# ScalarE gathers eight tiles row by row with plain DMAs, beside GpSimd's indirect gathers

## The diff under test

ScalarE now brings in the last tile (`ACT_TILE`) of four groups (12, 23, 34 and 45) in layer 1 and again in the destination stage; GpSimd leaves those tiles out. The node numbers of these tiles are turned from a column into a row by a transpose on TensorE, multiplied by 48, and kept in `act_at`. In each group's step ScalarE loads four of them at a time into registers and issues a plain DMA of one row of 192 bytes for each, twelve rows in a step; the 512 rows of a stage are through after 43 of its 49 steps. VectorE waits for both kinds of gather where a group has such a tile. GpSimd spreads its remaining gathers of tiles evenly over the steps as before.

```diff
--- before.py
+++ after.py
@@ -22,6 +22,11 @@
 DENSE_AHEAD = 3
 AHEAD1, AHEAD3 = 14, 8
 PIECE = CHUNK * D // 3
+
+ACT_FIRST, ACT_EVERY, ACT_TILE, LOADS = 12, 11, GT - 1, 4
+ACT_PER_STEP = 12
+ACT_GROUPS = list(range(ACT_FIRST, NG, ACT_EVERY))
+NACT = len(ACT_GROUPS)
 
 
 def gnn_kernel(nc, x, ids, dst_rows, ew, ea, w, b, w1, b1, w2, b2, out):
@@ -69,6 +74,8 @@
         dst_col = sb("dst_col", [P, NT])
         offset = sb("offset", [P, NT])
         row_all = sb("row_all", [P, NT], i32)
+        act_cols = sb("act_cols", [P, NACT, 2])
+        act_at = sb("act_at", [2 * NACT, P], i32)
         lines_i = sb("lines_i", [NG, GE], i32)
         lines = sb("lines", [NG, GE])
 
@@ -106,6 +113,8 @@
         bias_loaded, ids_loaded, lines_loaded = sem("bias_loaded"), sem("ids_loaded"), sem("lines_loaded")
         weights_loaded, consts_loaded, ea_loaded = sem("weights_loaded"), sem("consts_loaded"), sem("ea_loaded")
         bias_filled, filled, out_spare_filled = sem("bias_filled"), sem("filled"), sem("out_spare_filled")
+        act_cols_ready, act_rows_turned, act_at_ready = sem("act_cols_ready"), sem("act_rows_turned"), sem("act_at_ready")
+        act_gathered = sems("act_gathered", 2 * NACT)
         step = sem("step")
         consts_ready = sem("consts_ready")
         gathered = sems("gathered", IN_FLIGHT)
@@ -129,6 +138,18 @@
         def wait_dense_stored(eng, stored):
             for s in range(DENSE_SLOTS):
                 eng.wait_ge(stored[s], 16 * len(range(s, NC, DENSE_SLOTS)))
+
+        def on_act(phase, g):
+            return phase != 1 and g in ACT_GROUPS
+
+        def pool_tiles(phase, g):
+            return GT - on_act(phase, g)
+
+        def act_slot(phase, g):
+            return ACT_GROUPS.index(g) * 2 + phase // 2
+
+        def gathered_until(seq):
+            return 16 * sum(pool_tiles(*divmod(q, NG)) for q in range(seq % IN_FLIGHT, seq + 1, IN_FLIGHT))
 
         dense_at = [1 + c * (NG - 3) // NC for c in range(NC)]
 
@@ -202,14 +223,15 @@
                     pool.indirect_dma_start(to, bass.IndirectOffsetOnAxis(ap=row_all[:, i:i + 1], axis=0),
                                             tot_all[:, i, :], None, compute_op=ALU.add).then_inc(added, 16)
 
-            def interleaved(gather_tile, ahead, to, added, base, first_add):
-                done = ahead * GT
-                for i in range(done):
+            def interleaved(phase, gather_tile, ahead, to, added, base, first_add):
+                mine = [g * GT + t for g in range(NG) for t in range(pool_tiles(phase, g))]
+                first = done = ahead * GT
+                for i in mine[:first]:
                     gather_tile(i)
                 first_add()
                 for g in range(NG):
-                    upto = min(NT, ahead * GT + (NT - ahead * GT) * (g + 1) // (NG - 2))
-                    for i in range(done, upto):
+                    upto = min(len(mine), first + (len(mine) - first) * (g + 1) // (NG - 2))
+                    for i in mine[done:upto]:
                         gather_tile(i)
                     done = upto
                     add(to, g, added, base)
@@ -220,7 +242,7 @@
                 pool.wait_ge(filled, 16 * (NC + 1))
                 pool.wait_ge(row_ready, 1)
 
-            interleaved(gather_x, AHEAD1, agg, added1, 0, agg_filled)
+            interleaved(0, gather_x, AHEAD1, agg, added1, 0, agg_filled)
             pool.wait_ge(added1, 16 * NT)
             for i in range(NT):
                 gather_agg(i)
@@ -230,7 +252,7 @@
                 pool.wait_ge(out_spare_filled, 16)
                 wait_dense_stored(pool, out_stored)
 
-            interleaved(gather_x1, AHEAD3, out, added2, NG, out_begun)
+            interleaved(2, gather_x1, AHEAD3, out, added2, NG, out_begun)
 
         @block.vector
         def _(dve):
@@ -257,19 +279,24 @@
             passed(nc.vector.transpose(counted[:, :], count[:, 0:32]))
             passed(nc.vector.tensor_tensor(place[:, :], counted[:, 0:1], quarter[:, :], ALU.add))
             nc.vector.tensor_scalar(ident[:, :], count[:, 0:P], place[:, :], None, ALU.is_equal).then_inc(consts_ready, 1)
+            dve.wait_ge(ids_loaded, 16)
+            nc.vector.tensor_copy(act_cols[:, :, :], ids_all[:, ACT_FIRST::ACT_EVERY, :, ACT_TILE]).then_inc(act_cols_ready, 1)
+            dve.wait_ge(act_rows_turned, 1)
+            nc.vector.tensor_scalar(act_at[:, :], ps_hid[0:2 * NACT, 0:P], float(D), None, ALU.mult).then_inc(act_at_ready, 1)
             dve.wait_ge(lines_loaded, 16)
             nc.vector.tensor_copy(lines[:, :], lines_i[:, :]).then_inc(consts_ready, 1)
             for t in range(GT):
                 passed(nc.vector.tensor_scalar(spare[:, t:t + 1], place[:, :], float(NPAD + t * P), None, ALU.add),
                        nc.vector.tensor_scalar(earlier[t][:, :], count[:, 0:(t + 1) * P], float(-t * P), place[:, :], ALU.add, ALU.is_lt))
-            dve.wait_ge(ids_loaded, 16)
             passed(nc.vector.tensor_copy(dst_col[:, :].rearrange("p (g t) -> p g t", t=GT), ids_all[:, :, 1, :]))
             passed(nc.vector.tensor_tensor(offset[:, :].rearrange("p (g t) -> p g t", t=GT), dst_col[:, :].rearrange("p (g t) -> p g t", t=GT),
                                            spare[:, :].unsqueeze(1).broadcast_to([P, NG, GT]), ALU.subtract))
             dve.wait_ge(weights_loaded, 32)
 
             def wait_gathered(seq):
-                dve.wait_ge(gathered[seq % IN_FLIGHT], 16 * GT * (seq // IN_FLIGHT + 1))
+                dve.wait_ge(gathered[seq % IN_FLIGHT], gathered_until(seq))
+                if on_act(*divmod(seq, NG)):
+                    dve.wait_ge(act_gathered[act_slot(*divmod(seq, NG))], 16 * P)
 
             def centre(seq, rows):
                 passed(nc.vector.tensor_reduce(total[:, :], rows, AX.X, ALU.add))
@@ -383,9 +410,22 @@
                 nc.scalar.activation(tot_all[:, tiles_of(n % NG), :], ps_out[n % 2][:, 0:GT * D].rearrange("p (t d) -> p t d", d=D),
                                      ACT.Copy).then_inc(tot_ready, 1)
 
+            def gather_rows(phase, g0, source, columns):
+                for row in range(g0 * ACT_PER_STEP, min((g0 + 1) * ACT_PER_STEP, NACT * P), LOADS):
+                    k, p = divmod(row, P)
+                    q, i = act_slot(phase, ACT_GROUPS[k]), ACT_GROUPS[k] * GT + ACT_TILE
+                    _, starts = nc.values_load_multi_w_load_instructions(
+                        act_at[q:q + 1, p:p + LOADS], engines=[mybir.EngineType.Activation],
+                        skip_runtime_bounds_check_because="a node's id times D, and every table has a row for it")
+                    for r, start in enumerate(starts):
+                        act.dma_start(cat[p + r:p + r + 1, i, columns], source[bass.ds(start, D)].rearrange("(a d) -> a d", a=1))\
+                            .then_inc(act_gathered[q], 16)
+
+            act.wait_ge(act_at_ready, 1)
             square(0)
             root(0)
             for g in range(NG):
+                gather_rows(0, g, x.rearrange("n d -> (n d)"), to_src)
                 sums(g, ps_sum[g % 2])
                 totals(g)
                 if g + 1 < NG:
@@ -414,6 +454,7 @@
                 seq = 2 * NG + g
                 square(seq)
                 root(seq)
+                gather_rows(2, g, x1.rearrange("n d -> (n d)"), to_dst)
                 act.wait_ge(transposed, g + 1)
                 wait(act, hidden, g - 1)
                 nc.scalar.activation(catT[:, g % 2, :], ps_catT[:, :], ACT.Copy).then_inc(catT_ready, 1)
@@ -429,6 +470,9 @@
 
         @block.tensor
         def _(pe):
+            pe.wait_ge(consts_ready, 2)
+            pe.wait_ge(act_cols_ready, 1)
+            nc.tensor.transpose(ps_hid[0:2 * NACT, 0:P], act_cols[:, :, :].rearrange("p g k -> p (g k)"), ident[:, :]).then_inc(act_rows_turned, 1)
             pe.wait_ge(consts_ready, 3)
 
             def tile(t, width=P):
```

## The computation

```python
h = jnp.maximum(_layernorm(x, axis=-1), 0.0)
x = x + relu(segment_sum(adj_vals[:, None] * (h @ w)[src], dst) + b)      # layer 1
h = jnp.maximum(_layernorm(x, axis=-1), 0.0)
tmp = jnp.concatenate([h[dst], h[src], edge_attr], axis=1)
msg = jax.nn.relu(tmp @ W1 + b1) @ W2 + b2
x = x + segment_sum(msg, dst)                                             # layer 2
```

## Baseline

| | |
|---|---|
| median of 3 runs | 1516.58 us (1514.45 to 1517.34) |
| the profiled execution | 1516.1 us, span 1514.0 us |
| GpSimd (POOL) busy | 1183.2 us, 78% |
| TensorE (PE) busy | 831.1 us, 55% |
| VectorE (DVE) busy | 674.7 us, 45% |
| ScalarE (ACT) busy | 272.8 us, 18% |
| granted TensorE clock, mean | 0.723 |
| chain that ended last | POOL 52%, DMA 16%, issue 15%, PE 10% |

### One profiled run, no edit

How to read it: one execution, slowest core, us unless ns; L and a number is a source line. 1 busy time by engine, 2 the same in 40 slices (tenths; PEclk the granted TensorE clock), 3 DMA queues, 4 the chain that set the end, 5 groups by cost and what they waited for, 6 DMA issues and landing times.

```text
span 1514.0 us, 9050 instructions
## 1 busy us (share of the span) xinstructions
PE 831.1 (55%) x2254; PEld 311.1 (21%) x2254; DVE 674.7 (45%) x1870; ACT 272.8 (18%) x674; POOL 1183.2 (78%) x984
## 2 busy tenths in 40 slices
PE   4777764655454654100000058988868687675783
PEld 1222221211111211000000023333323233232231
DVE  6677744354434354155555544444323233233321
ACT  1111111101001101022223212222212122121210
POOL 6788888888888888677777777888888888888774
PEclk9999877767666767555555558888777677777777
DMA  9722222222222222489999811222222222222221
GB/s 352 227 24 23 23 20 21 19 21 21 18 20 21 18 21 18 123 321 363 347 345 354 315 21 17 16 16 16 16 16 16 16 15 16 16 16 16 15 14 9
DMA packets 122764, 125.04 MB, mean 83 GB/s; under 512 B 94695, under 2 KB 104743, under 8 KB 122712
## 3 DMA queue, kind: packets, MB, share of 16 engines
q0 software_dynamic: 75264, 24.15, 19.1%
q1 hardware_dynamic: 47448, 100.31, 18.3%
HBM read 56.75 MB, written 67.63 MB: 82 GB/s over the span
## 4 chain that ended last, share of the span: by engine, by line
POOL 52%; DMA 16%; issue 15%; PE 10%; DVE 3%; ACT 2%; POOLq 0%; SPq 0%; DVEq 0%
POOL agg L202 16%; POOL cat L186 12%; POOL out_rows L202 12%; POOL agg_src L186 11%; DMA agg<-work,row_all 8%; PE bank L446 6%; DMA out_rows<-work,row_all 6%; PE bank L440 1%; DVE work L293 1%; PE bank L495 1%; PE bank L487 1%; DMA cat<-x,ids_all 1%; DMA agg_src<-agg,ids_all 1%; ACT hidT L424 1%; DVE var L281 0%
## 5 line engine op out<-in xcount | busy, mean ns | idle before, releaser
L446 PE MATMUL bank<-work,wh 128*48 128x512 f32 x392 | 258.3, 822 | 255.3 <-DVE wh L288 255.3
L202 POOL DMA_INDIRECT out_rows<-work,row_all x196 | 307.5, 1569 | 74.2 <-issue 57.3
L202 POOL DMA_INDIRECT agg<-work,row_all x196 | 307.2, 1568 | 63.8 <-issue 59.2
L293 DVE TENSOR_SCALAR work<-bank,dst_col 128x512 f32<-128x512 f32 x392 | 266.6, 743 | 77.7 <-PE bank L446 77.7
L275 DVE TENSOR_REDUCE total<-cat 128x4 f32<-128x192 f32 x98 | 34.3, 350 | 503.1 <-DMA cat<-x,ids_all 273.5
L440 PE MATMUL bank<-lines,ident 49*128 49x512 f32 x196 | 113.9, 664 | 257.0 <-DVE work L321 248.8
L446 PE MATMUL bank<-work,msg 128*48 128x512 f32 x392 | 252.0, 802 | 0.4 <-DVE msg L347 0.4
L186 POOL DMA_INDIRECT cat<-in_x,ids_all x196 | 191.7, 978 | 63.8 <-issue 48.2
L186 POOL DMA_INDIRECT cat<-x,ids_all x196 | 190.5, 972 | 59.7 <-issue 46.9
L186 POOL DMA_INDIRECT agg_src<-agg,ids_all x196 | 186.0, 949 | 61.2 <-issue 59.1
L379 ACT ACTIVATE sumT<-bank 48x512 f32<-48x512 f32 x98 | 57.9, 591 | 523.9 <-PE bank L446 523.9
(11 more groups left out here) (42 smaller groups left out, 625.6 us busy)
## 6 DMA issues: line engine op xcount, KB each, us to landing
agg<-bias_rows SPq DMA_DIRECT2D x28, 672.0 KB, 12.9
work<-in_x SPq DMA_DIRECT2D x28, 672.0 KB, 7.4
work<-agg SPq DMA_DIRECT2D x28, 672.0 KB, 9.0
x<-work SPq DMA_DIRECT2D x28, 672.0 KB, 4.0
out_rows<-work SPq DMA_DIRECT2D x28, 672.0 KB, 5.5
cat<-in_x,ids_all POOLq DMA_INDIRECT x196, 2.5
cat<-in_ea SPq DMA_DIRECT2D x49, 64.0 KB, 2.1
agg<-work,row_all POOLq DMA_INDIRECT x196, 3.1
```

Of the source, the lines that this page charges most:

```text
L202: pool.indirect_dma_start(to, bass.IndirectOffsetOnAxis(ap=row_all[:, i:i + 1], axis=0), tot_all[:, i, :], None, compute_op=ALU.add).then_ ...
L293: last = nc.vector.tensor_scalar(same[:, g % 2, t, :], ps_dst[g % 2][:, :], dst_col[:, g * GT + t:g * GT + t + 1], None, ALU.is_equal)
L446: last = nc.tensor.matmul(bank[0:D, :], left[:, g % 2, t, :], same[:, g % 2, t, :], start=t == 0, stop=t == GT - 1)
```

## Timing with the edit

New time over old: 1.0065, so slower.

The changed kernel takes 1526.3 us (median of 3 runs, 1525.41 to 1527.62) against 1516.6 us before: 9.7 us or 0.65% slower, ratio 1.0065 with a 95% interval of 1.0047 to 1.0083.

What follows compares the result with a forecast made beforehand. GpSimd was taken to bound layer 1 (11.3 us a step) and the destination stage (12.0 us); eight gathers fewer at 1.27 us save 10.2 us, ScalarE's added rows staying hidden, giving 1507 us, range 1502 to 1540.

Steps and rivals of the forecast that it cites:

- the sign: Whole kernel: predicted faster, 1507 us, with chances faster 0.58, within 0.2% 0.07, slower 0.35.
- the overlap of the dear first issues: First 60 us: ScalarE's issues are dear (1.27 us on SyncE during the fill), but the first add comes only at some 80 us.
- A gather taken off GpSimd saves 1.27 us: Layer 1 and destination stage: four gathers leave GpSimd's queue in each, 8 x 1.27 = 10.2 us less in all.
- The same 5.1 us in the destination stage: Destination stage: four gathers fewer on GpSimd at 1.27 us each, saved in full because its queue sets the end.
- the tail: End of a stage: the work behind GpSimd's last gather stays as it is, so the saved gathers count in full.
- A row's steady price: ScalarE, each step with twelve rows: 0.35 us per issue and at most as much for load and address, 5 to 8 us.
- The forecast way to slower: Both stages: rows cost 0.8 us or more, ScalarE's loop becomes 13 us, adds wait; about 1590 us at worst; slower 0.35.
- the 1540 us that became the end of the range: The way to slower in one stage only: ScalarE's loop outlasts GpSimd's there, 43 steps losing about 1 us each, less 10.
- The forecast size: Whole kernel: 10.2 us less from eight gathers taken off GpSimd, four in each of two stages, giving 1507 us.

## Review

### Why the prediction was wrong

It forecast 1507 us, faster, and the kernel took 1526.3 us instead of 1516.6 us. The range up to 1540 us held the time; the sign was wrong.

**The main cause.** The kernel is slower because ScalarE issues the rows of layer 1's first two steps while the 28 large DMAs that fill the table of sums (`agg` in DRAM) occupy the DMA engines (busy share 1.00 between 20 and 60 us). Twelve rows then take 13.6 and 13.9 us instead of 6.2 us. ScalarE falls behind, VectorE centres its groups (takes the mean off their rows) later, and GpSimd's gathers of groups 11 to 14, each of which waits for the centring of the group eight before it, stand still for 16.8 us more than before. GpSimd sets the pace of the whole stage, so its first add, and all behind it, comes 16.9 us later (95.13 instead of 78.26 us). The gathers taken off it give back 5.2 us in layer 1 and 2.2 us in the destination stage, less than half. Four runs show the links of this. With the fill held back until step 6, twelve rows took 6.2 to 6.5 us from the start and those four gathers waited no longer than usual (ScalarE also began 4.2 us sooner there; with an equal start I estimate a wait of 0.9 us). With fifteen semaphores for layer 1's gathers instead of eight, the rows of the first steps were as slow as ever, the first add began at 78.34 us, and the kernel took 1510.4 us, ratio 0.9959 to the kernel before (0.9945 to 0.9973). With the same number of rows begun at step 3 it took 1511.7 us, ratio 0.9969 (0.9958 to 0.9981). With no rows in layer 1 it took 1515.1 us, and the loss was gone.

**The step that failed: the overlap of the dear first issues, "the issues are dear, but the first add comes only at some 80 us".** The prediction read from SyncE's fill that an issue costs about 1.27 us under load, and then let the cost go because the first add was far away. It looked for the consumer of ScalarE's work among the adds. But GpSimd's gathers depend on it too, through the ring of eight semaphores that lets a gather go out only when the group eight before it is centred, and the lead at the start is 14 groups. So the first add comes only after gathers that need groups 0 to 6 centred, and ScalarE's work is on that path.

The trace of the kernel before shows how much room there was. Timelines of VectorE, the centring of groups 3 and 6, and of GpSimd, the first gathers of groups 11 and 14, which wait for them:

```profile
43.08 0.36 DVE L276 SCALAR_TENSOR_TENSOR xc<-total,cat 128x192 f32<-128x192 f32 x1
...
67.92 0.36 DVE L276 SCALAR_TENSOR_TENSOR xc<-total,cat 128x192 f32<-128x192 f32 x1
...
60.78 0.95 POOL L186 DMA_INDIRECT cat<-in_x,ids_all  x1 [0.30 <-DVE xc L276]
...
75.76 0.94 POOL L186 DMA_INDIRECT cat<-in_x,ids_all  x1 [0.30 <-issue]
```

Where a gather really waited for its centring (after the change), it began 0.27 us behind the end of it. So group 11's gather could have begun at 43.7 us and had 17 us to spare, and group 14's at 68.55 us, with 7.2 us to spare. The slack shrinks because GpSimd gathers a group in 5.0 us here, while a group is centred every 7.7 to 9.4 us. The name in the bracket at 60.78 us misleads: that gather needs group 3, and the `xc` that ended just before it is group 5's, at 60.22 us.

How late the centring came after the change can be read from ScalarE's roots, which let VectorE go on to the next group. Before the change (timeline of ScalarE, roots of steps 0, 2 and 5):

```profile
20.98 0.30 ACT L374 ACTIVATE std<-var,eps 128x4 f32<-128x4 f32 x1 [1.77 <-DVE var L281]
...
41.69 0.30 ACT L374 ACTIVATE std<-var,eps 128x4 f32<-128x4 f32 x1 [0.42 <-DVE var L281]
...
66.53 0.30 ACT L374 ACTIVATE std<-var,eps 128x4 f32<-128x4 f32 x1 [0.42 <-DVE var L281]
```

After the change these three begin at 21.84, 59.20 and 89.36 us. The root of step 5, which comes just ahead of the centring that group 14's gather waits for, is 22.8 us late: 0.9 us at step 0, 16.7 us from the two steps in the fill, 5.3 us from the three steps behind it. One gather fewer lies in front of it, so the slack was 7.2 - 1.25 = 6.0 us, and 22.8 - 6.0 gives the 16.8 us of waiting. The two loaded steps alone would have used the slack up.

The last 5.3 us are not shown to be the rows' doing. The same three steps took 24.8 us before the change and 30.2 us after it, but 29.3 us also in the kernel with no rows in layer 1. Most of the difference is TensorE's clock: its sums of groups 2, 3 and 4 took 3.63, 5.33 and 3.63 us before, at a granted clock of 1.00, 0.68 and 1.00, and 5.99, 3.63 and 6.36 us after, at 0.60, 1.00 and 0.57, which is 3.4 us more (1.00 is 2.4 GHz; the lower values mix it with 1.2 GHz). In step 3 the rows themselves outlast the sums of 3.63 us. What made the clock differ stays open: after the change TensorE had stood idle for 8.45 us in the step before, waiting for ScalarE, but without rows in layer 1, where it had no such idle time, the clock of these sums was 0.68, 0.68 and 0.56.

**A gather taken off GpSimd saves 1.27 us: right in layer 1.** Four fewer gathers should give 5.1 us, and between the first add and the next stage the trace shows 5.2 us.

**The same 5.1 us in the destination stage: too much.** There the trace shows 2.2 us, because adds wait 17.6 instead of 14.6 us for ScalarE's totals, in the last eight steps, where the lead of the gathers is used up. The kernel with rows in this stage alone waits 17.9 us for them and was 0.9994 times the kernel before (0.9985 to 1.0004), no difference that can be measured. The prediction said that the tail stays as it is and did not ask whether a faster GpSimd would run into it one step earlier. That this is the reason is argued: the waits begin 119 us before the end of the span after the change, and 92 us before it in the kernel before. The rows of the last row steps also hold up a copy on ScalarE (4.61 us of issue at 1412 us, where the steps without rows wait 1.81 us), and no run separates the two. Timelines of GpSimd before and after (the first add that waits for totals beyond the usual gap), and of ScalarE after (the copy with and without rows before it):

```profile
1422.27 1.61 POOL L202 DMA_INDIRECT out_rows<-work,row_all  x1 [0.75 <-ACT work L383]
...
1405.28 1.61 POOL L223 DMA_INDIRECT out_rows<-work,row_all  x1 [0.48 <-ACT work L410]
...
1412.24 0.60 ACT L460 ACTIVATE catT<-bank 128x512 f32<-128x512 f32 x1 [4.61 <-issue]
...
1422.26 0.60 ACT L460 ACTIVATE catT<-bank 128x512 f32<-128x512 f32 x1 [1.81 <-PE bank L531]
```

**A row's steady price: right.** Forecast were 5 to 8 us a step for twelve rows; they took 6.2 us, 6.6 us with the first load. The forecast way to slower, a row of 0.8 us or more in every step, did happen, but in the two steps of the fill only: 13.55 / 12 = 1.1 us a row, and there it held up gathers and not, as forecast, adds waiting for totals. Its price was also added up too low: 43 steps at 1 us less the 10 us saved is 1516.6 + 43 - 10 = 1550 us for one stage, not the 1540 us that became the end of the range. Between 100 and 600 us GpSimd waits for no other engine. There ScalarE's copy of the sums still waits for TensorE in 34 steps and for ScalarE's own rows in 6; a step of ScalarE ended by its rows takes 9.7 us, below GpSimd's 11.3 us. In the destination stage the rows are paid out of the wait for TensorE's sums, which the prediction put at some 6 us a step and the trace before shows as 221.4 us in 49 waits, 4.5 us; after the change 39.0 us of it are left.

**The forecast size.** With the longer ring, and so without the waits of the first steps, the change is worth 1516.4 - 1510.4 = 6.0 us (4.1 to 8.3 us by the interval), not the 10.2 us of the sum: 3.0 us of the rest are the longer wait at the end of the destination stage, and the last 1.2 us lie within the interval.

### What to carry to other kernels

Ask of work moved to an idle engine when it runs, not only where: here a small DMA issue took 0.79 us instead of 0.21 us while bulk transfers kept the DMA engines full, so start such work behind them. Follow every semaphore that the relieved engine waits on back to the engine that takes the work, including those that only guard a ring; the slack of such a link stands in the trace before, as the time from the end of what is awaited to the start of what waits, and it is worked out for every member of the ring, since it can shrink from one to the next (17 us for group 11, 7.2 us for group 14). The engine that a profile names for a release without a wait need not be the one awaited. Removed work near the end of a stage pays only until the next wait, so look at which wait ends last in the final steps as well as in the middle.

### What the runs showed of the hardware

- The issue of one plain DMA of 192 bytes from ScalarE holds its queue for 0.21 us on quiet DMA engines and 0.79 us (up to 1.08 us) while their busy share is 1.00; SyncE's large issues went to 1.27 us in the same stretch. The Trainium skill, "DMA: Bandwidth & Descriptors", section "Issuing engines are not separate DMA queues", says that DMAs started by any engine run on the same 16 DMA engines and that starting them on several engines saves only the sequencer's time to initiate them. The trace agrees that a second issuing engine does not escape the load of the first.
- A load of four registers from SBUF took 0.58 us on ScalarE, and it too doubled, to 1.20 us, in the fill, though the trace does not list it among the kernel's DMA issues.
- The 1024 row DMAs of the change are 2048 packets on their own queue, two for each, 0.20 MB in all, and 0.1% of the DMA engines' time. What they cost here is time on the queue that issues them.
